# Logits in one run on VectorE, a reordered prologue with four FFN jobs, and no products of ones

## The diff under test

The eight logits run one after the other on VectorE, ahead of the bias additions and the queries' low parts; the turned logits and the weights by row are written to the bank `T` and no longer to the bank of the queries' transposes, so they wait for the key rows only. ScalarE's exponential of the logits comes ahead of the second sum of squares. TensorE has no products of ones any more. The prologue holds four FFN jobs instead of five; the fifth goes to step 8 of the loop. The two FFN weights are loaded in halves of 512 hidden columns, and the FFN jobs go through the first half of the columns for both halves of the rows, then through the second. GpSimd makes the low parts of the first query weights ahead of the second key scaling.

```diff
@@ -109,14 +109,13 @@
-FILL = 5
+FILL = 4
 STEPS = {HAD: (38, 39, 40, 41), DOWN: (50, 54, 57, 60),
-         FFU: (START,) * FILL + (1, 3, 5, 7, 9, 11, 13, 15, 17, 19, 21),
+         FFU: (START,) * FILL + (1, 3, 5, 7, 8, 9, 11, 13, 15, 17, 19, 21),
          WOUT: tuple(QT * q + 10 for q in range(QUADS - 2)) + (LAST - 3, LAST - 1)}
...
 BASE_STEPS = (56, 57, 61, 64)
-WARM = 22
@@ -135,14 +134,20 @@
-    jobs[START] = [(PROJ, 0), (PROJ, 1), (FFU, 0), (FFU, 1), (FFU, 2), (TURN, 0), (TURN, 1), (PROJ, 2), (FFU, 3),
-                   (FFU, 4), (TURN, 2), (PROJ, 3), (PROJ, 4), (PROJ, 5)]
+    jobs[START] = [(PROJ, 0), (PROJ, 1), (FFU, 0), (FFU, 1), (TURN, 0), (TURN, 1), (PROJ, 2), (FFU, 2), (PROJ, 3),
+                   (TURN, 2), (FFU, 3), (PROJ, 4), (PROJ, 5)]
     return jobs
...
 PLACE = {j: n for n, j in enumerate(ORDER)}
+
+
+def up_of(n):
+
+    side, r = divmod(n, HALVES * FC // 2)
+    return r // (FC // 2), side * (FC // 2) + r % (FC // 2)
@@ -281,7 +286,7 @@
         w2_in, wo_in, xr_in, o_out = sem("w2_in"), sem("wo_in"), sem("xr_in"), sem("o_out")
-        stage_in = [sem("stage_in%d" % i) for i in range(2)]
+        stage_in = [sem("stage_in%d" % i) for i in range(4)]
@@ -386,6 +391,13 @@
                 sp.dma_start(qkb_in[:, a, :], qkb[g * P:g * P + P, a * W:a * W + W]).then_inc(b_in[a], 16)
+
+            def load_up(side):
+
+                cols = slice(side * FF // 2, (side + 1) * FF // 2)
+                for n, src in enumerate((w1t, w3t)):
+                    sp.dma_start((w1f, w3f)[n][:, :, cols],
+                                 src.rearrange("p (k f) -> p k f", k=KC)[:, :, cols]).then_inc(stage_in[2 * side + n], 16)
@@ -395,14 +407,14 @@
             sp.dma_start(scrap("tables"), tables).then_inc(tables_in, 16)
-            for n, src in enumerate((w1t, w3t)):
-                sp.dma_start(stg[n][:, :], src).then_inc(stage_in[n], 16)
             sp.dma_start(c_spread, spread).then_inc(spread_in, 16)
             load_weights(0, 0)
+            load_up(0)
             load_bias(0, 0)
...
             sp.dma_start(mask_words[:, :], masks).then_inc(masks_in, 16)
+            load_up(1)
             load_weights(0, 2)
@@ -532,9 +544,9 @@
             k_scale(0)
-            k_scale(1)
             for k in range(KC):
                 weights_low(0, 0, k)
+            k_scale(1)
             rope_tables(TAB_Q, TAB_Q, QT, "qw", "qws", tabq_ready)
@@ -753,15 +765,14 @@
             squares(0)
+            block_exp()
             squares(1)
             factors(0)
-            block_exp()
             for k in range(KC):
...
             hidden_gate(1)
-            hidden_gate(2)
             act.wait_ge(late_in, 32)
@@ -770,20 +781,20 @@
             compressed_squares()
-            hidden_gate(3)
             compressed_norms()
             factors(2)
-            q_negate(2)
-            hidden_gate(4)
-            compressed_high()
-            compressed_values()
+            hidden_gate(2)
+            squares(3)
             act.wait_ge(plain_one, 1)
...
             high(2)
-            squares(3)
+            q_negate(2)
+            hidden_gate(3)
+            compressed_high()
+            compressed_values()
+            factors(3)
             for k in range(KC):
                 weights_high(0, 2, k)
-            factors(3)
             squares(4)
@@ -955,7 +966,7 @@
                 dve.wait_ge(lt_done, 1)
-                dve.tensor_scalar(c_lw[:, :, :].rearrange("c r t -> c (r t)"), X[0:CT, LG], par("bcmp", slice(0, CT)),
+                dve.tensor_scalar(c_lw[:, :, :].rearrange("c r t -> c (r t)"), T[0:CT, LG], par("bcmp", slice(0, CT)),
                                   None, ALU.add).then_inc(c_step, 1)
@@ -974,7 +985,7 @@
                 dve.wait_ge(wt_done, 1)
-                dve.tensor_tensor(c_bd[:, :, :], X[:, WT].rearrange("p (t o) -> p t o", o=1).broadcast_to([P, NT, CT]),
+                dve.tensor_tensor(c_bd[:, :, :], T[:, WT].rearrange("p (t o) -> p t o", o=1).broadcast_to([P, NT, CT]),
                                   cst("group").rearrange("p (o c) -> p o c", o=1).broadcast_to([P, NT, CT]),
@@ -1018,7 +1029,8 @@
                 dve.wait_ge(gate_done, n + 1)
-                dve.tensor_tensor(hid[:, n, :], f_a[:, :], bank_[:, HW:2 * HW], ALU.mult).then_inc(hid_done, 1)
+                half, j = up_of(n)
+                dve.tensor_tensor(hid[:, half * FC + j, :], f_a[:, :], bank_[:, HW:2 * HW], ALU.mult).then_inc(hid_done, 1)
@@ -1055,33 +1067,30 @@
             normalise_rows(1)
-            row_logits(0, 4)
+            row_logits(0, NT)
+            add_bias(0)
+            logits_less_maxima()
+            add_bias(1)
+            block_weights()
             queries_low(0)
-            add_bias(0)
             queries_low(1)
-            row_logits(4, 5)
-            add_bias(1)
-            row_logits(5, NT)
             sum_squares(0)
-            logits_less_maxima()
+            block_diagonal()
             sum_squares(1)
-            block_weights()
             hidden(0)
-            block_diagonal()
             hidden(1)
-            hidden(2)
             low(0)
...
             compressed_rows()
+            sum_squares(2)
+            rotate_entries()
+            hidden(2)
+            add_bias(3)
+            low(2)
+            sum_squares(3)
             hidden(3)
-            rotate_entries()
-            sum_squares(2)
-            hidden(4)
             compressed_low()
-            low(2)
-            add_bias(3)
-            sum_squares(3)
             add_bias(4)
@@ -1243,10 +1252,9 @@
                 pe.wait_ge(lg_done, NT)
-                pe.wait_ge(xql_done, KC)
-                pe.wait_ge(xqf_done, KC)
+                pe.wait_ge(xtl_done, KC + 1)
                 for r in range(RATIO):
-                    ins = pe.matmul(X[0:CT, r * NT:r * NT + NT], cs[:, CS["ident"][0] + r:CS["ident"][1]:RATIO],
+                    ins = pe.matmul(T[0:CT, r * NT:r * NT + NT], cs[:, CS["ident"][0] + r:CS["ident"][1]:RATIO],
                                     c_lg[:, :], start=True, stop=True)
@@ -1254,12 +1262,14 @@
                 for r in range(RATIO):
-                    ins = pe.matmul(X[:, WT], c_spread[:, r * P:r * P + P], c_lw[:, r, :], start=(r == 0),
+                    ins = pe.matmul(T[:, WT], c_spread[:, r * P:r * P + P], c_lw[:, r, :], start=(r == 0),
                                     stop=(r == RATIO - 1))
...
                 pe.wait_ge(bd_done, 1)
+                pe.wait_ge(xql_done, KC)
+                pe.wait_ge(xqf_done, KC)
                 for t in tiles:
@@ -1309,11 +1319,11 @@
             def up(n):
-                half, j = divmod(n, FC)
+                half, j = up_of(n)
                 bank_ = turn_of(FFU, n)
-                if n == 0:
-
-                    for staged in stage_in:
+                if j % (FC // 2) == 0 and half == 0:
+
+                    for staged in stage_in[2 * j // (FC // 2):2 * j // (FC // 2) + 2]:
                         pe.wait_ge(staged, 16)
@@ -1328,7 +1338,7 @@
-                pe.wait_ge(hid_done, (t // HT + 1) * FC)
+                pe.wait_ge(hid_done, HALVES * FC)
                 pe.wait_ge(had_done, KC * FF // W)
@@ -1354,38 +1364,29 @@
-            def keep_warm(n, where):
-
-                for _ in range(n):
-                    pe.matmul(where[:, 0:P], ones_f[:, :], ones_f[:, :], start=True, stop=True)
-
             pe.wait_ge(set_done, 2)
-            keep_warm(WARM, J[2])
             pe.wait_ge(consts_in, 16)
...
             query_rows()
-            keep_warm(6, J[2])
             pe.wait_ge(set_done, 3)
...
             project(1)
-            keep_warm(8, J[2])
+            turn_logits()
             up(0)
-            turn_logits()
             up(1)
             weights_by_row()
-            up(2)
             entries(range(0, NT // 2))
...
             compressed_rows()
+            up(2)
+            project(3)
+            turn_heads(2)
             up(3)
-            up(4)
             turn_compressed()
             order_values()
-            turn_heads(2)
-            project(3)
```

## The program it belongs to

```
def block(x):                                   # x: (4, 1024, 256)
    xn = layernorm(x)
    return x + attention(xn) * silu(ffn(xn))

def attention(h):                               # 16 heads of 128
    q = rope(rmsnorm(h @ Wq + bq))
    w = softmax((h @ Wcmp + bcmp).reshape(C, 4))             # logits: 4 tokens to an entry
    entries = einsum("cr,crh->ch", w, h.reshape(C, 4, HID))  # 256 compressed entries
    ck, cv = rope(rmsnorm(entries @ Wk + bk)), entries @ Wv + bv
    sparse = top-8 softmax of q . ck, over cv
    lk, lv = rope(rmsnorm(h @ Wlk + blk)), h @ Wlv + blv
    local = softmax of q . lk in a window of 128, over lv
    return (sparse + local) * 0.5 @ Wo + bo

def ffn(h):
    return fwht(silu(h @ W1.T) * (h @ W3.T)) @ W2.T          # 1024 hidden
```

## The kernel as it stood

| | |
|---|---|
| time, median of 3 runs | 330.33 us (328.67 to 330.89) |
| profiled execution | 328.92 us; span of its slowest core 327.1 us |
| busy share of the span | PE 94%, DVE 72%, ACT 70%, POOL 55% |
| chain that ended last | PE 74%, DVE 12%, ACT 8%, issue 3%, DMA 2% |
| granted TensorE clock, mean over a core | 0.988 to 0.995 |
| products of ones, 44 passes | from 1.09 us, 7.66 us long |
| first row transposes | from 14.21 us, after 5.45 us of idle TensorE |

### Its profile

How to read it: one execution, slowest core, us unless ns; L and a number is a source line. 1 busy time by engine, 2 the same in 40 slices (tenths; PEclk the granted TensorE clock), 3 DMA queues, 4 the chain that set the end, 5 groups by cost and what they waited for, 6 DMA issues and landing times.

```text
span 327.1 us, 6812 instructions; the slowest of 8 cores (322.2 to 327.1 us)
## 1 busy us (share of the span) xinstructions
PE 306.5 (94%) x2110; PEld 248.2 (76%) x2110; DVE 235.9 (72%) x881; ACT 229.2 (70%) x609; POOL 180.9 (55%) x272
## 2 busy tenths in 40 slices
PE   8399977879999999999999999999999999999986
PEld 8388864657888888786787868677878887988774
DVE  0868556889796868777799898958697658465442
ACT  1234646789797868786888678959797668685660
POOL 2227524866665553536779997956665353431330
PEclk9879999999999999999999999999999999999999
DMA  6996250213200100016200201110000000000000
GB/s 152 294 326 214 66 234 23 67 32 97 66 0 3 56 12 0 2 33 226 66 0 2 65 3 32 38 61 3 1 2 1 2 0 2 2 2 16 2 17 32
DMA packets 6563, 18.43 MB, mean 56 GB/s; under 512 B 608, under 2 KB 2784, under 8 KB 6016
## 3 DMA queue, kind: packets, MB, share of 16 engines
q1 hardware_dynamic: 6528, 18.00, 17.4%
HBM read 17.48 MB, written 0.52 MB: 55 GB/s over the span
## 4 chain that ended last, share of the span: by engine, by line
PE 74%; DVE 12%; ACT 8%; issue 3%; DMA 2%; POOL 0%; DVEq 0%; ACTq 0%; POOLq 0%
PE proj L1132 17%; PE context L1219 13%; PE proj L1353 9%; PE score L1132 8%; PE proj L1323 8%; PE turn L1201 5%; PE proj L1334 4%; PE proj L1169 3%; DMA wof<-x 2%; ACT pt L685 2%; DVE ss L830 1%; PE proj L1308 1%; ACT f_th L658 1%; PE score L1266 1%; DVE wof L926 1%
## 5 line engine op out<-in xcount | busy, mean ns | idle before, releaser
L458 POOL TENSOR_TENSOR y<-rot 128x256 f32<-128x256 f32 x36 | 26.3, 731 | 66.5 <-ACT sq L578 65.2
L685 ACT ACTIVATE pt<-turn 128x512 f32<-128x512 f32 (+1 forms) x61 | 33.0, 541 | 24.2 <-PE turn L1201 24.2
L477 POOL TENSOR_SCALAR prob<-prob,rden 128x256 f32<-128x256 f32 x64 | 30.6, 478 | 30.7 <-DVE rden L912 30.6
L450 POOL TENSOR_TENSOR rot<-y,tabc 128x256 f32<-128x256 f32 x36 | 26.2, 729 | 24.2 <-DVE y L825 15.2
L1219 PE MATMUL context<-pt,vf 128*128 128x128 f32 x252 | 38.4, 275 | 0.0
L636 ACT ACTIVATE prob<-sloc,nm,rq 128x256 f32<-128x256 f32 x64 | 38.2, 597 | 0.0
L879 DVE MAX8 st<-score 128x8 f32<-128x224 f32 (+3 forms) x64 | 22.1, 345 | 18.3 <-PE score L1132 18.3
L1201 PE MATMUL turn<-cs,prob 128*128 128x128 f32 x215 | 33.6, 273 | 0.6 <-ACT pt L685 0.6
L1219 PE MATMUL context<-pt,cvf 128*128 128x128 f32 x190 | 32.2, 279 | 1.2 <-ACT pt L685 1.0
L1219 PEld LDWEIGHTS context<-pt,vf 128*128 128x128 f32 x252 | 33.2, 192 | 0.0
L1219 PEld LDWEIGHTS context<-pt,cvf 128*128 128x128 f32 x190 | 28.5, 191 | 6.1 <-ACT pt L685 2.7
(11 more groups left out here) (164 smaller groups left out, 849.8 us busy)
## 6 DMA issues: line engine op xcount, KB each, us to landing
wst<-wqkv SPq DMA_DIRECT2D x12, 512.0 KB, 3.6
qkb_in<-qkb SPq DMA_DIRECT2D x8, 256.0 KB, 3.1
wof<-wo SPq DMA_DIRECT2D x1, 2048.0 KB, 8.3
stage<-w1t SPq DMA_DIRECT2D x1, 1024.0 KB, 14.0
stage<-w3t SPq DMA_DIRECT2D x1, 1024.0 KB, 16.3
stage<-w2t SPq DMA_DIRECT2D x1, 1024.0 KB, 6.9
wof<-x SPq DMA_DIRECT2D x1, 640.0 KB, 6.9
w2f<-tables SPq DMA_DIRECT2D x1, 528.0 KB, 11.6
```

Source lines behind the costliest of these rows:

```text
L458: pool.tensor_tensor(of[:, :, 0:ROT], rot1[:, :, :], rot2[:, :, :, :].rearrange("p h a d -> p h (a d)"), ALU.add).then_inc(rotated, 1)
L477: pool.tensor_scalar(prob[:, h, C:W], prob[:, h, C:W], rden[:, h, 1:2], 1.0, ALU.mult, ALU.mult).then_inc(p_ready, 1)
L685: act.activation(pt[:, i, 0:cols], turned_bank(m)[:, 0:cols], ACT.Copy).then_inc(pt_ready, 1)
```

## Forecast, written ahead of the run

TensorE, busy 94% of the span, was taken as the bound. A loop start some 5.2 us earlier, less 1.92 us for the FFN job in step 8, gave 330.3 - 3.3 = 327.0 us, range 324.6 to 330.0.

## On the chip

Slower: a run takes 6.1% more time than it did.

The changed kernel takes 349.78 us (348.82 to 350.06, five runs), the kernel before 330.33 us. The ratio is 1.0607, 95% interval 1.0548 to 1.0666: slower by 6%. The profiled execution took 348.82 us. The forecast was 327.0 us.

The account below looks back on a forecast made before the run.

Parts of the forecast that it names:

- Dropping the warming products costs nothing: At TensorE's head: row transposes wait for VectorE's normalised rows and ran at half clock despite the warming products; cost zero.
- the 1.34 and 1.78 us of the inner products: Products of ones in the prologue: 1.34 us behind the row transposes, 1.78 us behind the two key projections, on the chain.
- The entries start at 30.1 us, 4.7 us earlier: Prologue: 21.83 + 2.59 + 2 x 1.92 + 1.5 + about 0.3 us of waiting gives the entries' start.
- The loop starts 5.2 us earlier: At the first scores (52.59 us before): the entries' 4.7 us plus 0.5 us, so some 5.2 us earlier.
- The 0.5 us that were added: Between entries and first scores: one FFN job less, mostly overlapped before, claimed to save 0.5 us more.
- The moved FFN job costs its whole 1.92 us in the loop: Step 8 of the loop: TensorE full and ScalarE almost so, so the job adds all its 1.92 us.
- The row that stood for step 8: Profile row cited for step 8: TensorE full, ScalarE busy 9.78 of 10 us, used to claim the job's full 1.92 us.
- a clock risk: Prologue without warming products: clock stays at half longer or falls again in waits; 5 us more cost some 2.5 us.
- its other side: Strongest case against the forecast: half clock in the prologue, later FFN weights, crowded ScalarE; about 331.5 us, no separate chance.
- late FFN weights and a crowded ScalarE: Part of the 331.5 us case: split FFN weights arrive later and ScalarE is crowded at steps 7 to 9; no separate size.
- the gain ahead of the loop: Prologue up to the first scores: the loop was to start some 5.2 us earlier.
- the 3.3 us forecast: Whole kernel: net gain after the earlier loop start and the moved FFN job's cost, 330.3 - 3.3 = 327.0 us.

## Afterwards

### Why the prediction was wrong

**The main cause.** The changed order leaves TensorE's 8-column weights by row, a wait of 0.52 us for the block diagonal and the 32-column entries together, with both early FFN jobs ahead of them. With one FFN job moved between the weights and the entries, two calls swapped and all else kept, the kernel took 326.55 us instead of 349.78 us, and the clock of 0.81 was gone in all four runs. With a fifth FFN job put at that place instead it took 325.44 us, and again no run of four had it. The changed kernel falls to a granted clock of 0.81 at about 41 us on one to four pairs of neighbouring cores in every run, and stays there until about 202 us. It costs these limited cores 21.7 us of span (346.3 against 324.6 us on the four undisturbed cores in the same execution), and the slowest core is the time. The kernel before has it too, but in 3 runs of 38. Why just this sequence brings the 0.81 on was not found; neither the wait alone was changed, nor the timing of the cores against each other.

**"Dropping the warming products costs nothing": held for the head.** With the 22 products at the head alone left out, the kernel before kept its time (ratio 0.9988, interval 0.9971 to 1.0006). The forecast also took it from the chain that the 1.34 and 1.78 us of the inner products would come off. In the old order they did not: without them alone it took 1.0052 times as long (1.0017 to 1.0087). TensorE then waited up to 4.7 us for the FFN weights ahead of its first FFN job, and on three cores its clock fell to 0.50 behind the wait. They came off only in the new order, with the logits early and the FFN weights in halves: there 14 such products put back cost the undisturbed cores 2.4 us.

**"The entries start at 30.1 us, 4.7 us earlier": near in the mean, too little on the core it was read from.** The last logit was over at 21.1 us on core 2, and the entries began at 26.77 us on core 7, where they had begun at 34.82 us. Averaged over the eight cores of the profiled executions they began 3.9 us earlier (28.4 against 32.3 us), and 4.1 us earlier with the swap (28.2 us).

**"The loop starts 5.2 us earlier": held only where the clock stayed up.** On the four undisturbed cores the first scores came 1.1 us earlier (48.8 against 49.9 us, same cores), because the clock was 0.50 for 3.4 to 6.9 us between about 29 and 40 us, in the entries and what follows. In the kernel with the swap, where six of eight cores have no such stretch, they came 4.6 us earlier (45.9 against 50.4 us, eight cores). The 0.5 us that were added because one FFN job less would stand between the entries and the first scores rest on a miscount: two stand there in both kernels, and the job taken out stood ahead of the entries. That the stretch still came out 0.4 us shorter with the swap (17.7 against 18.1 us) is luck.

**"The moved FFN job costs its whole 1.92 us in the loop": too dear.** From the first scores to the end the undisturbed cores took 1.1 us more than before, and 0.6 us more in the kernel with the swap. Against the kernel with the fifth job between the weights and the entries and none in step 8, whose loop is otherwise that of the swap, it is 1.3 us more (275.2 against 273.9 us). The row that stood for step 8, from 90 to 100 us, mostly covers what follows; step 8 ran from 88.1 to 90.8 us.

**The step that failed** is that the clock of the loop stays as it was. The forecast had a clock risk, but as 5 us more at half clock, worth 2.5 us, and ended its other side at 331.5 us, of which 2 us, for late FFN weights and a crowded ScalarE, have no working. It knew only the 0.50 level that the rows showed. The level of 0.81 stood in no row of the slowest core, and it lasts 161 us; at 0.19 of the clock that is up to 31 us, of which 21.7 us reached the end. A second step failed under it, the gain ahead of the loop: the half-clock stretch in and behind the entries took back most of it, so the undisturbed cores of the profiled execution took 324.6 us as before, and 323.9 us in the mean of the five runs, where the kernel before took 325.4 to 326.0 us in the mean of its undisturbed cores, chip by chip. That is 1.5 to 2.1 us less and not the 3.3 us forecast. Only where both stretches are gone or nearly gone is the sum near: 3.55 us less than the kernel before beside it with the two calls swapped (326.55 against 330.10 us).

**Rivals.** The missing products of ones were the natural suspect, and fell: with the 22 of the head put back the changed kernel took 351.47 us, with the inner 14 it took 351.51 us. So did the load of the output weights, which then began beside a full TensorE (held back: 349.26 us), and the new order behind the compressed rows (the old one put back: 350.79 us). The half-clock stretch as the trigger is unlikely: 14 products of ones among the entries took it from six of eight cores in one execution, and still four of five runs had limited cores (354.48 us), two of them at a mean clock of 0.913, which by an estimate is too high to contain it. That the entries merely start later is unlikely too: with the inner 14 products back they began 3 us later than in the changed kernel, and three of four runs had limited cores.

### What to carry to other kernels

Look at the granted clock of every core, not of one, and over several runs: the new order was no slower on undisturbed cores (324.6 us in both) and 6% slower as a program. When a reorder groups the narrow products of a small chain, try a wide real product of the main work between them; here that was a swap of two calls and worth some 23 us, and whether it holds in other kernels no run shows. Look for the reason of a fallen clock ahead of the fall: here the swap at about 25 us decided over a fall at about 41 us that lasted half the kernel.

### What the runs showed of the hardware

- A third level of the clock, 0.81, beside 0.50 and 1.00. It begins on pairs of neighbouring cores and lasts about 161 us (41 to 202 us) in the profiled execution. In three other kernels whose profiled execution had limited cores it began at about 40 to 42 us and lasted about 160 to 162 us as well. It ended while the load went on: from 203 to 250 us TensorE was busy 44.94 of 47 us at a clock of 1.00. The Trainium skill ("TensorE: Matmul & The Clock Gate", Part 1, on the peak-current limiter) has a limit of 13/16 of the clock, which takes a whole die once three of its cores run dense matmuls and holds while the load lasts. The level agrees with the trace (13/16 is 0.8125). The extent, the end and the onset do not, and there the measurement stands: cores 0 and 1 stayed at 0.99 beside 2 and 3 at 0.903 on one die, and with all eight cores at work the kernel before had no limited core in 35 of 38 runs.
- In some runs it held nearly throughout: in the kernel before without its head products one run took 379.68 us, with cores 4 to 7 at a mean clock of 0.816 to 0.835 and cores 0 to 3 at 0.995 and above.
- Products of ones don't stand in for real ones. 14 of them among the entries left four of five runs with limited cores; one FFN job between the weights by row and the entries left none of eight, over two kernels. The same section of the Trainium skill has it that operands of all ones don't trip the limiter, as it goes by the current. The runs don't speak against it: the changed kernel has no such products and had limited cores in five runs of five. Whether ones count as load at all no run here shows.
- A wait of TensorE inside the prologue costs more than itself: behind a wait of 4 us (18.16 to 22.29 us, old order without the inner products) the clock was 0.50 until about 25.8 us, and the next FFN job took 3.65 us instead of 1.99 us.
- The clock record can show 1.00 where the passes are slow: in the changed kernel, whose TensorE idles until its first transposes at 12.02 us on core 7, two passes took 0.63 us until about 15 us and 0.39 us behind it, all at a recorded 1.00.
